# Causal attention: rotated high and low parts stacked in one tile and placed by one product; values rounded from PSUM

### What does this kernel compute?

```python
q = (x @ Wq + bq).reshape(B, T, N_Q, d).transpose(0, 2, 1, 3)
k = (x @ Wk + bk).reshape(B, T, N_KV, d).transpose(0, 2, 1, 3)
v = (x @ Wv + bv).reshape(B, T, N_KV, d).transpose(0, 2, 1, 3)
q = _rope(q)
k = _rope(k)
qg = q.reshape(B, N_KV, g, T, d)
scores = jnp.einsum('bhgnd,bhsd->bhns', qg, k) * (1.0 / jnp.sqrt(jnp.float32(d)))
mask = jnp.tril(jnp.ones((T, T), dtype=bool))
att = jax.nn.softmax(jnp.where(mask, scores, -jnp.inf), axis=-1)
y = jnp.einsum('bhns,bhsd->bhnd', att, v)
y = y.transpose(0, 2, 1, 3).reshape(B, T, C // g)
return y @ Wo + bo
```

### What does the change do?

High and low parts of the keys stand in one tile, one above the other, and those of the queries in another; a placement is one product instead of two. ScalarE rounds and VectorE (or GpSimd) subtracts for keys and queries separately, on 64 partitions each. The rounded values are written straight from PSUM with the bias added, and their low parts are made later: those of the first half after the second half's rotation. The selection matrix has half the columns.

```diff
-        self.sel = sb("sel", [P, 2 * (HP + NKV), P], F32R)
+        self.sel = sb("sel", [P, HP + NKV, P], F32R)
...
-        rot_hi = sb("rot_hi", [P, S], F32R)
-        rot_lo = sb("rot_lo", [P, S], F32R)
+        keys_parts = sb("keys_parts", [P, S], F32R)
+        queries_parts = sb("queries_parts", [P, S], F32R)
...
+        def parts_of(kind):
+
+            return (keys_parts, slice(CKV, P), slice(0, CKV)) if kind == "K" else (queries_parts, slice(0, CKV), slice(CKV, P))
+
...
-                    dve.wait_ge(hi_ready, 1)
-                    nc.vector.tensor_tensor(rot_lo[:, cols], rot[:, cols], rot_hi[:, cols].bitcast(F32), ALU.subtract)\
-                        .then_inc(lo_ready[0], 1)
+                    for n, kind in enumerate("KQ"):
+                        parts, high, low = parts_of(kind)
+                        dve.wait_ge(hi_ready, n + 1)
+                        nc.vector.tensor_tensor(parts[low, cols], rot[high, cols], parts[high, cols].bitcast(F32), ALU.subtract)\
+                          .then_inc(lo_ready[0], 1)
 
             def values(f):
...
-                nc.vector.tensor_tensor(v_rows[:, tiles, :], ps_f[SLOT_NO[slot] % NBANKS][:, 0:ST * CKV].rearrange("p (t c) -> p t c", c=CKV),
-                                        w.bv[:, :].unsqueeze(1).to_broadcast([P, ST, CKV]), ALU.add).then_inc(ring_dve, 1)
-                dve.wait_ge(ring_dve, taken_before(slot, False) + 1)
-                at = [(h, h % HP * PART, v_rows[:, tiles, h * DA:(h + 1) * DA]) for h in range(NKV)]
-                for h, c, v in at:
-                    last = nc.vector.tensor_copy(w.vals[:, tiles, h, c:c + DA], v)
-                last.then_inc(vals_step, 1)
-                dve.wait_ge(vals_step, 2 * f + 1)
-                for h, c, v in at:
-                    last = nc.vector.tensor_tensor(w.vals[:, tiles, h, c + LOW:c + LOW + DA], v, w.vals[:, tiles, h, c:c + DA].bitcast(F32),
-                                                   ALU.subtract)
+                src = ps_f[SLOT_NO[slot] % NBANKS][:, 0:ST * CKV].rearrange("p (t c) -> p t c", c=CKV)
+                bias = w.bv[:, :].unsqueeze(1).to_broadcast([P, ST, CKV])
+                for h in range(NKV):
+                    c, mine = h % HP * PART, slice(h * DA, (h + 1) * DA)
+                    nc.vector.tensor_tensor(w.vals[:, tiles, h, c:c + DA], src[:, :, mine], bias[:, :, mine], ALU.add)
+                nc.vector.tensor_tensor(v_rows[:, tiles, :], src, bias, ALU.add).then_inc(ring_dve, 1)
+
+            def low_values(f):
+
+                tiles = slice(f * ST, (f + 1) * ST)
+                dve.wait_ge(ring_dve, taken_before(("V", f, 0), False) + 1)
+                for h in range(NKV):
+                    c = h % HP * PART
+                    last = nc.vector.tensor_tensor(w.vals[:, tiles, h, c + LOW:c + LOW + DA], v_rows[:, tiles, h * DA:(h + 1) * DA],
+                                                   w.vals[:, tiles, h, c:c + DA].bitcast(F32), ALU.subtract)
                 last.then_inc(vals_step, 1)
...
                         rotate(a, b)
+                        if (a, b) == (1, 1):
+                            low_values(0)
...
                         values(a)
+                        if a == 1:
+                            low_values(1)
...
-                pool.wait_ge(lo_ready[0], 1)
+                pool.wait_ge(lo_ready[0], 2)
...
-                pool.wait_ge(hi_ready, 2)
-                nc.gpsimd.tensor_tensor(rot_lo[:, cols], rot[:, cols], rot_hi[:, cols].bitcast(F32), ALU.subtract).then_inc(lo_ready[1], 1)
+                for n, kind in enumerate("KQ"):
+                    parts, high, low = parts_of(kind)
+                    pool.wait_ge(hi_ready, n + 3)
+                    nc.gpsimd.tensor_tensor(parts[low, cols], rot[high, cols], parts[high, cols].bitcast(F32), ALU.subtract)\
+                      .then_inc(lo_ready[1], 1)
+                    pool.wait_ge(lo_ready[1], n + 1)
...
-                nc.scalar.activation(rot_hi[:, half_rows(f)], rot[:, half_rows(f)], ACT.Copy).then_inc(hi_ready, 1)
+                for kind in "KQ":
+                    parts, rows, _ = parts_of(kind)
+                    nc.scalar.activation(parts[rows, half_rows(f)], rot[rows, half_rows(f)], ACT.Copy).then_inc(hi_ready, 1)
...
-                nc.tensor.matmul(dst[:, :], w.sel[:, 2 * of, :], rot_hi[:, cols], start=True, stop=False)
-                return nc.tensor.matmul(dst[:, :], w.sel[:, 2 * of + 1, :], rot_lo[:, cols], start=False, stop=stop)
+                parts = queries_parts if of < HP else keys_parts
+                return nc.tensor.matmul(dst[:, :], w.sel[:, of, :], parts[:, cols], start=True, stop=stop)
...
                 if kind == "Q":
+                    if b == 0:
+                        pe.wait_ge(lo_ready[a], 2)
```

More of the change, by code:

```diff
@@ L1564, in __init__ @@
         self.bq_raw = sb("bq_raw", [CKV, 2, QG], until=until_ready)
-        self.sel_in = sb("sel_in", [P, 2 * (HP + NKV), P], until=until_ready)
+        self.sel_in = sb("sel_in", [P, HP + NKV, P], until=until_ready)
         self.stats_ready = sem("stats_ready")
@@ L2047, in value_piece @@
                 if m == 0:
+                    pe.wait_ge(vals_step, 1)
+                if m == FIRST_OF[2]:
                     pe.wait_ge(vals_step, 2)
-                if m == FIRST_OF[2]:
-                    pe.wait_ge(vals_step, 4)
                 if m == FIRST_OF[u] and u >= 2:
@@ L2089, in attention_tables @@
     rope = np.stack([np.tile(cos, (2 * 2 * NKV, 1)) * scale, np.tile(np.concatenate([-sin, sin]), (2 * NKV, 1)) * scale], axis=1)
-    sel = np.zeros((P, HP + NKV, 2, P), f)
+    sel = np.zeros((P, HP + NKV, P), f)
     key_ones = np.zeros((P, HP), f)
@@ L2096, in attention_tables @@
             q, k = h * DA + e, CKV + h * DA + e
[L2097 to L2100, removed]
+            sel[q, h // HP, [up + e, up + DA + e]] = 1
+            sel[q + CKV, h // HP, up + PART - DA + e] = 1
+            sel[k, HP + h, [up + e, up + PART - DA + e]] = 1
+            sel[k - CKV, HP + h, up + DA + e] = 1
         key_ones[up + MAX_ROW:up + MAX_ROW + 2, h % HP] = 1
@@ L2107, in attention_tables @@
                 add[h * PART + LOW + c, h * AUG + c] = 1
-    return {"a_rope": rope, "a_sel": sel.reshape(P, -1, P), "a_key_ones": key_ones, "add_parts": add}
+    return {"a_rope": rope, "a_sel": sel, "a_key_ones": key_ones, "add_parts": add}
 def attention_inputs(w, halves):
```

### Where does the old version spend its time?

How to read it: one execution, slowest core, us unless ns; L and a number is a source line. 1 busy time by engine, 2 the same in 40 slices (tenths; PEclk the granted TensorE clock), 3 DMA queues, 4 the chain that set the end, 5 groups by cost and what they waited for, 6 DMA issues and landing times.

```text
span 386.4 us, 6499 instructions; the slowest of 8 cores (383.0 to 386.4 us)
## 1 busy us (share of the span) xinstructions
PE 370.7 (96%) x2179; PEld 283.4 (73%) x2179; DVE 272.8 (71%) x653; ACT 220.9 (57%) x486; POOL 200.4 (52%) x204
## 2 busy tenths in 40 slices
PE   7979999999999999999999999999989999999997
PEld 6847877778778878777777677787646677666786
DVE  3884886678769678767867987828774966771942
ACT  1885767376665565764666654533417496781532
POOL 2465475556665466466477676651416666520500
PEclk9988999999999999999999999999989999999999
DMA  7980102017020010000000000180000000000001
GB/s 174 313 214 1 57 0 70 0 34 218 29 68 2 0 54 2 2 2 0 2 0 3 1 1 3 63 232 5 0 0 1 2 3 0 0 2 0 3 0 56
DMA packets 9522, 15.59 MB, mean 40 GB/s; under 512 B 2705, under 2 KB 6418, under 8 KB 9362
## 3 DMA queue, kind: packets, MB, share of 16 engines
q1 hardware_dynamic: 8946, 14.92, 13.6%
q10 hardware_dynamic: 544, 0.26, 0.2%
HBM read 14.65 MB, written 0.52 MB: 39 GB/s over the span
## 4 chain that ended last, share of the span: by engine, by line
PE 78%; DVE 13%; issue 3%; ACT 3%; DMA 1%; POOL 1%; SPq 0%; DVEq 0%; POOLq 0%; ACTq 0%
PE proj L990 15%; PE ps_w L1101 11%; PE ps_o L1062 7%; PE ps_s L1041 7%; PE ps_o L1056 6%; PE ps_u L1075 5%; PE ps_y_c L2055 5%; PE ps_b_c L2032 2%; PE ps_f_c L1970 2%; DVE part_max_c L1754 2%; DVE vals_c L1742 2%; DVE qT L586 1%; DMA x_sb<-in_x 1%; PE bank_b L1401 1%; PE bank_a L1401 1%
## 5 line engine op out<-in xcount | busy, mean ns | idle before, releaser
L915 POOL TENSOR_TENSOR swapped<-swapped,sin_sb 128x512 f32<-128x512 f32 x40 | 53.3, 1335 | 39.5 <-ACT swapped L791 39.5
L939 POOL TENSOR_TENSOR v_dec_lo<-v_dec,v_dec_hi 128x512 fp32r<-128x512 f32 x28 | 36.3, 1295 | 38.2 <-ACT v_dec_hi L826 37.8
L990 PE MATMUL proj<-xnT_hi,wkq_hi 128*128 128x512 f32 x74 | 44.3, 599 | 0.0
L929 POOL TENSOR_TENSOR q_dec<-qT,outer_sb 128x512 f32<-128x512 f32 x28 | 41.1, 1468 | 4.1 <-DVE qT L586 2.5
L790 ACT ACTIVATE swapped<-proj 64x512 f32<-64x512 f32 x37 | 22.0, 595 | 28.1 <-PE proj L990 28.0
L1041 PE MATMUL ps_s<-qT,kT 128*128 128x512 f32 x64 | 34.2, 616 | 2.0 <-DVE qT L586 1.9
L1863 POOL TENSOR_TENSOR probs_lo_c<-probs_c,probs_hi_c 128x512 fp32r<-128x512 f32 (+3 forms) x29 | 27.9, 982 | 15.7 <-ACT probs_hi_c L1906 15.4
L835 ACT ACTIVATE oT_hi<-ps_o 128x512 fp32r<-128x512 f32 x28 | 16.6, 594 | 33.5 <-PE ps_o L1062 33.5
L815 ACT ACTIVATE v_dec<-v_rows,vdecay_sb 128x128 f32<-128x128 f32 x112 | 35.6, 389 | 0.3
L1062 PE MATMUL ps_o<-scores,v_rows 128*128 128x512 f32 x64 | 33.8, 611 | 0.9 <-issue 0.9
L586 DVE TENSOR_TENSOR qT<-qT,swapped 128x512 f32<-128x512 f32 x32 | 32.5, 1035 | 1.4 <-POOL swapped L915 1.4
(11 more groups left out here) (308 smaller groups left out, 970.2 us busy)
## 6 DMA issues: line engine op xcount, KB each, us to landing
raw_wo<-in_wo SPq DMA_DIRECT2D x4, 512.0 KB, 3.7
w<-in_w SPq DMA_DIRECT2D x2, 1024.0 KB
raw_kq<-in_wkq SPq DMA_DIRECT2D x3, 640.0 KB, 4.4
x_sb<-in_x SPq DMA_DIRECT2D x4, 256.0 KB, 5.8
rope_c<-in_a_rope SPq DMA_DIRECT2D x1, 1024.0 KB, 8.2
decay_sb<-in_decay SPq DMA_DIRECT2D x1, 768.0 KB, 11.5
outer_sb<-in_outer SPq DMA_DIRECT2D x1, 768.0 KB, 13.4
sel_in_c<-in_a_sel SPq DMA_DIRECT2D x1, 768.0 KB, 7.1
```

Source lines behind the costliest of these rows:

```text
L915: nc.gpsimd.tensor_tensor(swapped[:, r % NSWAP, :], swapped[:, r % NSWAP, :], sin[:, f * HALF:(f + 1) * HALF], ALU.mult)\
L929: nc.gpsimd.tensor_tensor(q_dec[:, s % 2, :, :], qT[:, f, :, i * P:(i + 1) * P], outer[:, g * GROUP:(g + 1) * GROUP, :], ALU.mult).then_in ...
L939: nc.gpsimd.tensor_tensor(v_dec_lo[:, n % 2, :], v_dec[:, n % 2, :], v_dec_hi[:, n % 2, :].bitcast(F32), ALU.subtract)\
L990: last = nc.tensor.matmul(dst, lhs(k, a), rhs(k, b), start=i == 0, stop=i == len(PRODUCTS) - 1)
```

### How fast was the old version?

| | us |
|---|---|
| median of 3 runs | 388.99 (388.94 to 390.12) |
| the profiled execution, time | 388.78 |
| the profiled execution, span of the slowest core | 386.4 |
| busy: PE, DVE, ACT, POOL | 370.7, 272.8, 220.9, 200.4 |
| attention, 272 to 284 us: PE, DVE, ACT, POOL busy of 12.00 | 9.72, 10.89, 4.62, 4.72 |
| attention, 284 to 296 us: the same | 11.46, 7.50, 5.21, 3.07 |
| granted clock of PE in 272 to 284 and in 284 to 296 | 1.00 and 0.86 |
| attention, 304 to 330 us: the same, of 26.00 | 25.84, 18.67, 18.38, 16.88 |

### What did the forecast say?

VectorE and the chain behind it, not TensorE's work, were taken to bound the start of the causal attention. 2.7 + 0.6 + 1.5 - 0.3 = 4.5 us gained, from 389.0 to 384.5 us, range 381.8 to 387.2.

### Faster or slower?

New time over old: 0.9882, so faster.

| | before | after |
|---|---|---|
| median, us | 388.97 (4 runs) | 384.33 (384.04 to 384.53, 4 runs) |
| ratio | | 0.9882, 95% interval 0.9858 to 0.9905 |
| the profiled execution, time and span of its slowest core | 388.78, 386.4 | 384.04, 382.1 |

A forecast was written before the change was run, and what follows sets the result against it.

The forecast's parts named there:

- That the casts and not TensorE's work set the pace: Start of the causal attention: VectorE, with four value casts of 4.78 us, and the chain behind it set the pace.
- 2.7 us from the maxima's earlier start: First half: PSUM reads replace four casts, VectorE is free 3.8 us earlier, but maxima need queries and keys; 2.7 us gained.
- A higher clock, named as a possible further gain and left out of the sum: Four matmuls took 2.89 us at a lowered clock behind TensorE's wait for VectorE; a shorter wait may keep it up; unsized.
- 0.6 us from shorter casts in the second half: Second half of the rows: the four value casts shrink from 1.50 us to about 0.9 us, 0.6 us gained.
- 0.3 us for GpSimd's added subtraction: One GpSimd subtraction of 1.28 us ahead of the probabilities' low parts; most of it slack, 0.3 us lost.
- 1.5 us from halved placements: Placements lose one of two products, 3.7 us of TensorE; 1.5 us counted, since the early ones wait for ScalarE.
- The way to a slower kernel, 390.5 us by a falling clock and GpSimd's added work: TensorE idle earlier, clock lower for longer, GpSimd's extra 1.28 us, queries' later low part: 390.5 us; slower given 0.04.
- The low parts of the first half in an idle wait: First half's low parts of the values, 0.63 us before, move behind the maxima into an idle wait.

### Why the time was as predicted, and which terms were not

The main cause of the measured outcome, 4.6 us less (ratio 0.9882), is the removal of four small casts on VectorE that read and write SBUF while GpSimd ran its bias addition. They took 4.78 us there, and 0.50 us in a kernel whose only difference is that this addition is narrowed to one column; that kernel took 384.40 us against 388.83 us, nearly the gain of the change. With the new values alone and no stacking the kernel took 383.76 us. The stacking alone took 393.02 us, and the changed kernel with nothing but the casts put back 392.11 us. Below, places are counted from the addition that completes the first half's rotation, on the core of each profile; the first maximum is VectorE's first reduction of scores behind it, and a unit is one half of the rows for one pair of heads, so that unit 2 is the first of the second half.

**That the casts and not TensorE's work set the pace:** right, and the reason was read rightly from the rows, in which the casts span the same time as the bias addition. The forecast named this only as coincidence in time; the narrowed addition showed it to be the cause. The Trainium skill's page "SBUF — State Buffer", section "Who interferes with whom", says that casts in a two-port mode, and VectorE instructions with two inputs in SBUF beside a GpSimd instruction that reads SBUF, exclude GpSimd from a shared pair of ports and are excluded by it for a whole instruction. The traces agree for VectorE's side: two of the four casts took 2257 and 2398 ns, where the two bias additions took 2357 and 2401 ns and the shortest cast 181 ns; and instructions with one input in PSUM took 0.62 us for four, beside GpSimd's additions. That VectorE holds up GpSimd in turn no run here shows: the two additions took 4.72 us beside the casts and 4.68 us beside the reads of PSUM.

**2.7 us from the maxima's earlier start:** right. The first maximum starts 2.78 us earlier after the rotation, and VectorE then waits for the scores, as forecast.

**A higher clock, named as a possible further gain and left out of the sum:** it came and should have been counted. From the end of the first maxima to the next rotation's first step 2.94 us passed before and 1.27 us with the values alone, which has the same instructions in between: 1.67 us. Before, TensorE had waited 1.65 us for VectorE, and the granted clock was 0.58 in the 4 us that followed; with the values alone it was 1.00.

**0.6 us from shorter casts in the second half:** this step failed. The forecast priced the instructions that were replaced, and they did shrink from 1.48 to 0.62 us; it did not price the low parts behind them, which went from 1.45 to 3.44 us. They still read two tiles in SBUF, and GpSimd now never pauses beside them. From the read of the values to the next maximum the stage takes 4.35 us instead of 3.36 us: 0.99 us lost where 0.6 us were forecast as gained. The new values are not what loses it: with them alone the stage takes 2.45 us, 0.91 us less than before. With one unread GpSimd subtraction added to that kernel it takes 3.60 us, and with the stacking 4.35 us.

**0.3 us for GpSimd's added subtraction, "most of it slack":** mis-sized. GpSimd's own work was slack, but what it does to VectorE was not: the same subtraction, read by nobody, stretched four subtractions of VectorE from 0.73 to 2.69 us in the kernel with the values alone, and unit 2 ended 1.15 us later. By the ratios to before, 0.9884 and 0.9913, that kernel lost 1.1 us, within intervals that overlap; the kernel before lost 1.2 us by the same subtraction (ratio 1.0030, 1.0009 to 1.0051).

**1.5 us from halved placements:** too much for what reached the end; 0.48 us is what two placements gave on the chain. Compared with the values alone, the changed kernel reads the second half's values 1.25 us earlier, but ends unit 2 0.41 us later on its profiled core and 1.5 to 1.65 us later on the four cores where its clock fell behind that read. It takes 384.33 against 383.76 us, at ratios to before that can't be told apart (0.9882 and 0.9884). So beside the new values, stacking gives nothing that these runs can tell from zero, and beside the old ones it costs 1.2%.

**The way to a slower kernel, 390.5 us by a falling clock and GpSimd's added work:** it is there. The stacking alone goes that way and further (393.02 us, granted clock 0.83 in 294 to 314 us on every core); the new values keep the changed kernel off it on four cores and limit it on the other four.

**The low parts of the first half in an idle wait:** they grew from 0.63 to 1.71 us beside GpSimd's rotation and stood on the chain of waits ahead of the maxima of unit 1, which end 5.60 us after the rotation's last step instead of 4.13 us. It cost nothing, since the stage up to the values goes by GpSimd's rotation and took 7.92 us, 7.97 us before.

On the profiled cores the span is 4.30 us shorter (386.4 and 382.1 us), and this is where it went; the profiled executions differ by 4.74 us, so 0.4 us lie outside the spans.

| part, in order of time | us gained |
|---|---|
| ahead of the rotation | +0.07 |
| first maximum starts earlier | +2.78 |
| the first maxima take longer | -0.29 |
| higher clock up to the next rotation | +1.67 |
| two placements, one ahead of each of that rotation's two projections | +0.48 |
| on the way to the second half's values | +0.05 |
| the second half's values and low parts | -0.99 |
| the maxima behind them | +0.24 |
| from there to the end | +0.29 |

The forecast's own terms, 4.5 us in sum, were together about 1.9 us too large, and the uncounted 1.67 us of the clock stood against that. So the time was met in part by luck, by errors that cancel; only the first term was right by itself.

### What carries over to other kernels?

A VectorE instruction that takes many times its kind's shortest, beside a long GpSimd instruction, may be waiting for it, as the casts here were; test that before its own form, and give it an operand in PSUM, if the data is still there, or move GpSimd's work. A pause of GpSimd can be what keeps VectorE's small instructions short, so work added to an engine that is off the critical path has its price in the other engine, to be looked for in the first stage where both touch SBUF. And where a wait has brought TensorE's clock down, as the profile's rows by stretch show, removing the wait can give more than its length: here 1.67 us behind 2.78 us.

### What did the runs show of the hardware that was not expected?

- Instructions of VectorE on 128x64 elements with all operands in SBUF: four casts took 0.50, 1.47, 2.85 and 4.78 us, four subtractions 0.63, 0.73, 1.45, 1.71, 2.44, 2.69 and 3.44 us, by what GpSimd did beside them. With the input in PSUM four took 0.61 or 0.62 us every time.
- GpSimd lost little or nothing by it: its two bias additions took 4.72 us beside the casts and 4.68 us beside the reads of PSUM.
- The granted clock fell on all cores in one kernel and on some in another at the same place: in the changed kernel it is 0.91 in 294 to 314 us on four cores, on which unit 2 ends 33.6 to 33.8 us after the rotation's addition, and 1.00 on the other four, on which it ends at 32.5 us. What decides between them no run showed; VectorE's instructions ahead of it lie at the same distances, within 0.04 us, on all eight.
